# Attention loop: the third of four value sums of a group moves next to the fourth

### What does this kernel compute?

```python
q = apply_axial_rope((x @ Wq).reshape(b, n, 32, 16), pos_map)
k, v = jnp.split(ctx @ Wkv, 2, axis=-1)
k = apply_axial_rope(k.reshape(b, ctx_n, 32, 16), ctx_pos_map)
v = v.reshape(b, ctx_n, 32, 16)
logits = jnp.einsum('bqhd,bkhd->bhqk', q, k) * scale
w = jax.nn.softmax(logits, axis=-1)
attn = jnp.einsum('bhqk,bkhd->bqhd', w, v)
```

### Which lines change?

In the list that orders the loop, the third `v` moves from behind the tenth `k` to just ahead of the fourth `v`. Nothing else differs; the number of instructions is the same.

```diff
     RG = 4
-    STEP = "q k0 k1 k2 v v k2 q m0 k1 q k2 k0 k1 q k2 v k1 q k0 q k1 k2 v c q k0 k1 k2 n q".split()
+    STEP = "q k0 k1 k2 v v k2 q m0 k1 q k2 k0 k1 q k2 k1 q k0 q k1 k2 v v c q k0 k1 k2 n q".split()
     KEYS = [int(s[1]) for s in STEP if s[0] == "k"]
```

### What did one profiled run look like?

One profiled execution on the slowest core, in us unless ns is written; L12 is line 12 of the kernel. 1 busy time (PEld: TensorE's weight loads), 2 busy tenths in 40 slices (PEclk: granted clock), 3 DMA queues, 4 the chain that ended last, 5 costly groups with the idle time before them and its releaser, 6 DMA issues. The chain is left out here.

```text
span 1581.1 us, 21473 instructions
## 1 busy us (share of the span) xinstructions
PE 1453.9 (92%) x6233; PEld 633.5 (40%) x6245; DVE 1138.1 (72%) x1660; ACT 974.1 (62%) x1544; POOL 545.9 (35%) x346
## 2 busy tenths in 40 slices
PE   5788988988989999999999798899999999999999
PEld 2344434434444444444444343332333333244444
DVE  7999999999995422222223769899999999637985
ACT  3999999998954011111111542587878878877764
POOL 0689699798971630000003655605000000000000
PEclk7799999999989999999999999999999999999999
DMA  5212314114114484457523725453232332220464
GB/s 188 69 57 86 93 46 115 54 41 120 61 31 178 164 221 160 143 199 264 196 87 127 240 96 164 151 190 91 73 95 73 79 89 72 60 107 14 86 138 123
DMA packets 142519, 183.41 MB, mean 116 GB/s; under 512 B 55491, under 2 KB 89667, under 8 KB 141427
## 3 DMA queue, kind: packets, MB, share of 16 engines
q1 hardware_dynamic: 120918, 134.58, 29.1%
q0 software_dynamic: 6624, 23.14, 4.8%
q10 hardware_dynamic: 14912, 24.89, 4.7%
HBM read 109.29 MB, written 54.92 MB: 104 GB/s over the span
## 5 line engine op out<-in xcount | busy, mean ns | idle before, releaser
L1839 DVE TENSOR_REDUCE a_mx<-a_s 128x2 f32<-128x1024 f32 x256 | 303.3, 1218 | 28.0 <-PE a_s L1955 24.5
L283 POOL TENSOR_TENSOR m_hs<-m_hs,m_C 128x1024 f32<-128x1024 f32 x128 | 301.9, 2385 | 57.4 <-DVE m_hs L508 56.7
L508 DVE TENSOR_TENSOR_SCAN m_hs<-m_dA,m_d 128x512 f32<-128x512 f32 x256 | 294.4, 1200 | 14.8 <-PE m_d L663 12.5
L663 PE MATMUL m_d<-ident_sb,m_dBuT 128*128 128x128 f32 x1024 | 160.1, 289 | 19.7 <-DVE m_hs L508 12.6
L389 ACT ACTIVATE m_dA<-m_dt,m_negA 128x512 f32<-128x512 f32 x256 | 168.0, 712 | 13.7 <-DMA m_dt<-m_dt 12.0
L663 PEld LDWEIGHTS m_d<-ident_sb,m_dBuT 128*128 128x128 f32 x1024 | 116.5, 145 | 145.7 <-DVE m_hs L508 78.6
L1293 PE MATMUL e_gu<-e_w,e_xgT 128*128 x376 | 169.1, 592 | 0.0
L367 ACT ACTIVATE m_dBuT<-m_dtuT,m_BT 128x512 f32<-128x512 f32 x241 | 157.8, 712 | 0.1
L1955 PE MATMUL a_s<-ring_sb 96*128 96x512 bf16 x512 | 150.6, 384 | 5.7 <-DVE a_mx L1839 2.8
L958 ACT ACTIVATE e_sg<-e_gu 128x256 f32<-128x256 f32 x47 | 18.0, 384 | 222.9 <-PE e_gu L1293 222.9
L678 PE MATMUL m_y<-m_hs,m_fold 128*64 128x512 f32 x512 | 142.1, 636 | 3.7 <-POOL m_hs L283 3.7
(11 more groups left out here) (335 smaller groups left out, 2441.6 us busy)
## 6 DMA issues: line engine op xcount, KB each, us to landing
e_w<-in_ex_gu SPq DMA_DIRECT2D x16, 1024.0 KB, 6.6
ring_sb<-qk_dram SPq DMA_DIRECT2D x64, 192.0 KB, 3.1
xg_dram<-zeros_sb SPq DMA_DIRECT2D x47, 256.0 KB, 3.1
e_xg<-xg_dram ACTq DMA_DIRECT2D x47, 256.0 KB, 2.7
yg_dram<-attn_sb ACTq DMA_DIRECT2D x47, 256.0 KB, 2.1
m_C<-c_dram SPq DMA_DIRECT2D x64, 128.0 KB, 2.9
m_dt<-m_dt SPq DMA_DIRECT2D x64, 128.0 KB, 2.4
e_w<-in_ex_dn SPq DMA_DIRECT2D x16, 512.0 KB, 8.5
```

Of the source, the lines that this page charges most:

```text
L283: pool.tensor_tensor(hs[:, J % RH], hs[:, J % RH], C2[:, N % RC].unsqueeze(1).broadcast_to([P, 2, L]), ALU.mult).then_inc(s_hc, 1)
L508: dve.tensor_tensor_scan(hs[:, J % RH, h], dA[:, j % RA], pd[j % RD][:], 0.0, ALU.mult, ALU.add)\
L663: last = pe.transpose(pd[j % RD][:, t * P:(t + 1) * P], dBuT[:, N % 2, t, g], ident[:])
L1839: dve.tensor_reduce(mx[:, r % 2, h * TB + 2 * c:h * TB + 2 * c + 2], psc[c][:], AX.X, ALU.max)\
```

### What were the times without the change?

| | before |
|---|---|
| time, median of 3 runs | 1583.55 us |
| span of the profiled execution | 1581.1 us |
| busy over the span: TensorE / VectorE / ScalarE | 92% / 72% / 62% |
| busy from 1160 to 1200 us: TensorE / VectorE / ScalarE | 39.85 / 36.49 / 31.57 us of 40 |
| granted TensorE clock from 1080 to 1360 us | 1.00 |
| score matmuls recorded between 1080 and 1320 us (16 in a group) | 324 |
| maxima of VectorE in the whole run (L1839) | 256, 1218 ns each |

### What was predicted before the run?

TensorE nearly always busy, VectorE close behind, two score banks linking them: 4.62 + 0.1 + 2.80 + 0.64 + 3.99 = 12.15 us a group against 11.85, 0.30 more in 29 groups, about 8.7 us; forecast 1592 us, between 1585 and 1600.

### What happened to the run time?

Run time went up by 0.87%.

The changed kernel takes 1596.87 us, the median of five runs (1593.36 to 1599.04), against 1583.43 us for the kernel before (1582.46 to 1584.0). The ratio is 1.0087, with a 95% interval from 1.0073 to 1.01: 13.4 us slower. The two profiled executions span 1593.4 and 1581.1 us.

A forecast was written before the change was run, and what follows sets the result against it.

The forecast's parts named there:

- the one gap that VectorE cannot bridge: Between a group's sixth and seventh score: the moved third sum lengthens it from 1.94 to 2.80 us; slower, chance 0.75.
- The chain added up from the rows of before: Attention loop, one group: four maxima, sixth score, seventh score, its maximum, next group's first maximum; 12.15 us in all.
- The group of before, 11.85 us: Attention loop before the change: average group between 1080 and 1320 us, 240 us / (324/16), set against 12.15 us.
- The saving of the pair: Value sums on TensorE: two singles made a pair save about 0.2 us a group, with the changeover ahead of one.
- The strongest way to the other side: Attention loop: scores keep far enough ahead for TensorE alone to set the pace; 0.2 us in 31 groups, 1577 us; faster 0.13.
- Where TensorE waits: Ahead of the sixth score, which needs the fourth maximum: the freed time turns into TensorE waiting there.

### Why was the prediction right, and what it sized wrongly?

**Direction and cause: right.** The forecast was 1592 us, between 1585 and 1600, slower, because the moved value sum lands in the one gap that VectorE cannot bridge; measured were 1596.87 us. The main cause of the 13.4 us is this chain: VectorE takes its first four maxima of a group, only then may TensorE start the sixth score (there are two score banks), and 2.82 us of TensorE's work, with two sums in it instead of one, pass before the seventh score starts. VectorE has two maxima left to do in that time and then stands idle for 1.14 to 1.22 us, where it waited 0.40 and 0.25 us before. A group lasts 12.20 us instead of 11.69. Three comparisons show it. With VectorE's maxima cut to half their keys, the two orders (that of the change with its key scores in another order of banks) differ by 0.03 us a group in place of 0.51. With the sums in the same gap but apart, which makes the gap 0.23 us longer, the group grows by the same 0.23 us. And with the key scores in another order of banks, which leaves 0.1 to 0.2 us of TensorE's wait for ScalarE (0.45 to 0.54 us in the changed kernel, its most visible new wait in the profile), the group stays at 12.20 us.

**The chain added up from the rows of before: right.** Four maxima 4.62 us, 0.1 until the sixth score, 2.80 to the seventh, 0.64 until its maximum, 3.99 to the next group: 12.15 us forecast, 12.20 measured from reciprocal to reciprocal. In one group of the changed kernel's trace the same terms are 4.67 us to the sixth score, 2.82, 0.64 and 3.99.

**The group of before, 11.85 us: mis-sized.** This is the term that made the forecast 8.7 us where 13.4 were measured. It was an average, 240 us divided by the groups counted from their recorded matmuls. That stretch also held group ends that are 0.23 us longer (the ends of rounds of the loop) and one disturbed group of 12.93 us. The chain on the other side of the subtraction held neither. An ordinary group lasted 11.69 us, so the difference was 0.51 us and not 0.30, and 29 groups make 14.8 us. The rows of before held this already: in the group from which the chain was taken, 1172.07 - 1160.46 = 11.61 us pass from the first maximum to the first of the next group, 0.54 less than the 12.15. That the whole time comes so near to 14.8 us is partly chance: in the profiled executions, 12.3 us apart, two groups near the end without scores by query added 2.7 us, for which the chain does not account, while the two disturbed groups of before and the parts around the loop took 0.9 and 3.7 us off. The two sides of a difference of a few per cent have to be measured in the same way, from one mark to the same mark a group later.

**The saving of the pair, about 0.2 us of TensorE: right in size, and outweighed.** The second of two sums takes 0.86 us where a single takes 1.05 and a changeover ahead of it, and moving the two sums of the gap apart cost 0.23 us a group. Inside the gap the saving counts, but the second sum still makes that gap 0.88 us longer (1.94 to 2.82). The Trainium skill, TensorEngine Tiling (Array Packing), Key Properties, says that a change of the tiling mode drains TensorE; the 0.23 us agree with a cost for each change between the whole array and its column strips, though no run takes it apart.

**The strongest way to the other side, 1577 us if TensorE alone set the pace: wrong as it was priced.** With VectorE out of the way the pair should have gained about 0.2 us a group. It lost 0.03, and the timeline shows 0.25 us of waiting between two key scores, where before the single sum stood; by its place it is the wait for ScalarE to empty a bank, which was not tried apart.

**Where TensorE waits: half right.** It was forecast to wait ahead of the sixth score for the fourth maximum. In the changed kernel it waited earlier, 0.45 to 0.54 us ahead of a key score, for ScalarE, and reached the sixth score just as the maximum was done. With the key banks in another order the wait for ScalarE fell to 0.1 to 0.2 us and 0.30 us of waiting for the maximum appeared. Both waits ran side by side; only the one for VectorE lies on the chain.

### What carries over to other kernels?

In an in-order stream that feeds another engine, an instruction's place is a price of its own: ask how much work the consumer has in hand when a long stretch of other work begins, and put no more there than the banks in hand cover. Here two banks are two maxima, some 2.4 us, against a gap of 2.82 us plus 0.64 until the result can be read, and saving 0.2 us of the busiest engine in each group cost the group 0.5 us. A new wait that the profile names is no cause until it has been taken away: the largest one of TensorE, that for ScalarE, ran in the shadow of the wait for VectorE.

### What did the runs show of the hardware that was not expected?

One distance grew by 2.17 us instead of 0.51 (from 10.49 to 12.66 us): that of the last group but one, which has no more scores by query. With its single sums gone from between the key scores, TensorE waits for ScalarE there for 1.7 of the 4 us from 1394 to 1398, and then its clock fell. The timeline of TensorE in the changed kernel, and the windows of the same stretch (busy time and count of each engine, then the granted clock, the share of the DMA engines and GB/s):

```profile
1394.69 0.39 PE L1981 MATMUL a_pv<-ring_sb 99*128 99x512 bf16 x1 [0.47 <-ACT a_pr L1745]
1394.91 0.65 PE L1981 MATMUL a_t<-ring_sb 99*128 99x512 bf16 x2
1395.77 0.39 PE L1981 MATMUL a_pv<-ring_sb 99*128 99x512 bf16 x1 [0.20 <-ACT a_pr L1745]
1396.74 0.61 PE L1981 MATMUL a_t<-ring_sb 99*128 99x512 bf16 x2 [0.59 <-ACT a_pr L1745]
1397.83 0.51 PE L1981 MATMUL a_t<-ring_sb 99*128 99x512 bf16 x1 [0.47 <-ACT a_pr L1745]
1398.13 0.63 PE L1981 MATMUL a_pv<-ring_sb 99*128 99x512 bf16 x1
1398.69 3.22 PE L1995 MATMUL a_pv<-early_sb,a_va 128*17 128x512 f32 x16
```

```profile
1396.00:1398.00 2.00, 0.94 (x4) 0.23 (x4) 0.00 (x0) 2.00 (x5) 0.00 (x0) 0.99 0.00 0
1398.00:1400.00 2.00, 2.00 (x10) 0.33 (x12) 0.00 (x0) 1.34 (x3) 0.00 (x0) 0.50 0.00 0
1400.00:1402.00 2.00, 2.00 (x13) 0.28 (x6) 0.00 (x0) 0.01 (x1) 0.00 (x0) 0.66 0.00 0
```

TensorE was busy 0.94 of 2 us from 1396 to 1398, and from 1398 to 1400 us the granted clock was 0.50, the lower level of 1.2 GHz. The pair of sums that fell into it took 3.22 us in place of 1.91, and the clock was back at 1.00 from 1402. In the order of before the same stretch stayed at 1.00: there a single sum stood between the waits.

That the waits alone bring the clock down is not shown. It fell to 0.50 near the end of two more kernels with the moved sum, the one with the two sums apart (1408 to 1410 us) and the one with other key banks and half maxima (1362 to 1364 us, after TensorE had been busy 3.13 of the 4 us from 1358). With other key banks and full maxima it stayed at 1.00 in the same stretch, though TensorE was busy only 2.92 of 4 us there (1400 to 1404); the two groups without scores by query then lasted 0.4 us more than before together, and not 2.7.
